# Moving the first work of the attention stage: table loads, first tile's order, value-weight pieces

## The edit

The staging buffers of two key-weight pieces move to an area that the wide query products of head 14 free, and their load waits for these. The row tables are then loaded without the wait on `wk_lo`. In the first batch the rotation of the key rows comes behind the first tile's maximum and exponential, the last two query pieces are both evicted at tile 0, the split of the key rows moves to tile 1, and the value-weight pieces move from tiles 0 to 3 to tiles 2 to 5 (their staging buffers change order).

```diff
--- before.py
+++ after.py
@@ -706,7 +706,7 @@
         heads_of = (lambda t: t.rearrange("p (h d) -> p h d", d=DC))
         wk1 = [heads_of(f16(96 + 8 * k, H * DC)) for k in range(2)]
         wk0 = [[heads_of(wkv[k]) for k in range(2)], [heads_of(f16(68 + 8 * k, 8 * DC)) for k in range(2)]]
-        wkst = [[None, None, f32(88, TOK), f32(92, TOK)], [f32(k, TOK) for k in (128, 132, 176, 180)]]
+        wkst = [[None, None, f32(96, TOK), f32(100, TOK)], [f32(k, TOK) for k in (128, 176, 180, 132)]]
 
         QA_PARTS = [(0, 0), (0, 1), (1, 1), (1, 0)]
         QA = [[[f16(112 + 8 * s + 4 * d + 2 * k, TOK) for k in range(2)] for d in range(2)] for s in range(2)]
@@ -829,11 +829,13 @@
                 e.dma_start(ksin[l], io["ksin"][l]).then_inc(kt_ld[l], 16)
             tables(0)
             e.dma_start(kvst[0], io["ctx"][0, 0]).then_inc(kv_ld[0], 16)
+            e.wait_ge(xc_mm, 90)
+            e.wait_ge(we_lo, 4)
             for n in (2, 3):
                 e.dma_start(wkst[0][n], io["wk"][0, :, n * TOK:(n + 1) * TOK]).then_inc(wk_ld[0], 16)
             e.dma_start(kvst[1], io["ctx"][1, 0]).then_inc(kv_ld[1], 16)
+            tables(1)
             e.wait_ge(wk_lo, 2)
-            tables(1)
             e.wait_ge(y_used, 48)
             for n in range(4):
                 e.dma_start(wkst[1][n], io["wk"][1, :, n * TOK:(n + 1) * TOK]).then_inc(wk_ld[1], 16)
@@ -966,24 +968,26 @@
                     if r in (4, 6) and not first:
                         mean(b * 2 - 1, r // 6)
                     exp_(b * 8 + r, r)
+                    if first and r == 0:
+                        kmul(0, 1)
                     if not (first and r == 0):
                         low(b * 8 + (r - 1), (r - 1) % 4)
                     total(b * 8 + r, r % 2)
-                    if first and r < 2:
-                        start_qa(e, r + 2)
+                    if first and r == 0:
+                        start_qa(e, 2)
+                        start_qa(e, 3)
                     if r in ((2, 3, 4, 5) if first else (0, 1, 4, 5)) and not last:
                         qa(b + 1, 1 - s, (0, 1, 0, 1, 2, 3)[r])
-                    if first and r == 0:
+                    hi(b, r, first)
+                    if first and r == 1:
+                        khi(0, 0, 1)
                         klo(0, 0, 1)
-                    hi(b, r, first)
                     if r in (3, 7) and not first:
                         vals(b * 2 - 2 + r // 4, r // 4, b - 1)
                     if r in (3, 7) and not last:
                         khi(b + 1, 1 - s, r // 7)
-                    if first and r < 4:
-                        wk1(r)
-            kmul(0, 1)
-            khi(0, 0, 1)
+                    if first and 1 < r < 6:
+                        wk1(r - 2)
             batch(0, 0, first=True)
             with e.Fori(0, 7) as i:
                 batch(i * 2 + 1, 1)
```

## The computation

```python
x = x + _xattn(_layernorm(x), ctx_512)          # 16 batches of 64 queries, 512 context rows
x = x + _deltanet(_layernorm(x))
x = x + _mlp(_layernorm(x))

def _xattn(hidden_q, kv_c):                     # H = 16 heads
    q_hk  = (hidden_q @ Wq.T).reshape(B, S, H, K)
    q_big = rope_q(einsum('bshk,hkq->bshq', q_hk, w_kc_q))
    kv_r  = rope_k(kv_c)                        # kv * cos + rotate_half(kv) * sin
    q_r   = einsum('bshq,hqr->bhsr', q_big, W_qr)
    k_r   = einsum('bld,hdr->bhlr', kv_r, W_kr)
    attn  = softmax(einsum('bhsr,bhlr->bhsl', q_r, k_r))
    ctx_c = einsum('bhsl,bld->bhsd', attn, kv_r)
    ctx_lat = einsum('bhsd,hkd->bhsk', ctx_c, w_kc_kv)
    return ctx_lat.transpose(0, 2, 1, 3).reshape(B, S, H * K) @ Wo.T
```

## Where the time went without the edit

| | |
|---|---|
| time before, median of 3 runs | 2543.61 us (2542.12 to 2545.39) |
| the profiled execution: its own time | 2552.1 us |
| the profiled execution: its span | 2550.3 us |
| mean granted TensorE clock | 0.981 |
| PE (TensorE matmul) busy | 2435.4 us, 95% |
| DVE (VectorE) busy | 1528.9 us, 60% |
| ACT (ScalarE) busy | 1031.1 us, 40% |
| POOL (GpSimd) busy | 848.5 us, 33% |
| share of PE in the chain that ended last | 76% |

### Its profile

How to read it: one execution, slowest core, us unless ns; L and a number is a source line. 1 busy time by engine, 2 the same in 40 slices (tenths; PEclk the granted TensorE clock), 3 DMA queues, 4 the chain that set the end, 5 groups by cost and what they waited for, 6 DMA issues and landing times.

```text
span 2550.3 us, 39459 instructions
## 1 busy us (share of the span) xinstructions
PE 2435.4 (95%) x15153; PEld 1171.9 (46%) x15153; DVE 1528.9 (60%) x1897; ACT 1031.1 (40%) x1389; POOL 848.5 (33%) x465
## 2 busy tenths in 40 slices
PE   6999998599999989979999999999998999999999
PEld 2333333355555544435554445555443444444444
DVE  5666667677777721157766666776115446666654
ACT  4212212466666621134335555654113343443422
POOL 4777777466766500020008604553002000000000
PEclk9999999799999999989999999999999999999999
DMA  4111111455555441101113212655112211222721
GB/s 145 36 53 35 52 61 61 120 120 115 115 117 119 99 129 50 50 26 48 54 39 60 58 41 66 128 121 116 58 50 99 83 34 64 77 92 92 262 84 58
DMA packets 293644, 209.56 MB, mean 82 GB/s; under 512 B 241840, under 2 KB 260272, under 8 KB 293296
## 3 DMA queue, kind: packets, MB, share of 16 engines
q1 hardware_dynamic: 275568, 204.91, 29.0%
q0 software_dynamic: 1088, 2.16, 0.5%
q10 hardware_dynamic: 16896, 1.18, 0.4%
HBM read 139.92 MB, written 17.96 MB: 62 GB/s over the span
## 4 chain that ended last, share of the span: by engine, by line
PE 76%; POOL 8%; issue 7%; DVE 6%; ACT 3%; DMA 0%; ACTq 0%; SPq 0%; POOLq 0%; DVEq 0%
PE ps L177 38%; PE ps L1816 17%; PE ps L904 6%; PE ps L889 6%; POOL arena L688 5%; PE ps L1248 3%; PE ps L873 2%; PE ps L919 2%; DVE arena L642 1%; POOL wlo L163 1%; DVE arena L1237 1%; POOL arena L681 1%; PE ps L290 1%; PE ps L527 0%; ACT whi L136 0%
## 5 line engine op out<-in xcount | busy, mean ns | idle before, releaser
L177 PE MATMUL ps<-arena,whi 128*128 128x512 f16 x3584 | 929.6, 382 | 31.8 <-DVE arena L365 19.0
L177 PEld LDWEIGHTS ps<-arena,whi 128*128 128x128 f16 x3584 | 343.4, 98 | 486.1 <-issue 71.0
L177 PE MATMUL ps<-arena,wlo 128*128 128x512 f16 x1792 | 536.5, 381 | 0.0
L1816 PE MATMUL ps<-arena,whi 128*128 128x512 f16 x1344 | 399.7, 379 | 0.0
L177 PEld LDWEIGHTS ps<-arena,wlo 128*128 128x128 f16 x1792 | 176.1, 98 | 214.1 <-issue 4.7
L642 DVE TENSOR_TENSOR arena<-ps,arena 128x1024 f32<-128x1024 f32 x192 | 221.4, 1217 | 86.8 <-PE ps L569 86.8
L688 POOL TENSOR_TENSOR arena<-arena 128x1024 f32<-128x1024 f32 x96 | 225.8, 2374 | 113.9 <-DVE arena L642 113.9
L1816 PE MATMUL ps<-arena,wlo 128*128 128x512 f16 x672 | 254.7, 379 | 0.0
L167 DVE SCALAR_TENSOR_TENSOR wlo<-wst,whi 128x1024 f16<-128x1024 f32 x64 | 80.6, 1259 | 211.7 <-ACT whi L136 211.7
L1816 PEld LDWEIGHTS ps<-arena,whi 128*128 128x128 f16 x1344 | 131.5, 98 | 158.5
L136 ACT ACTIVATE whi<-wst 128x1024 f16<-128x1024 f32 x64 | 67.5, 1055 | 297.4 <-PE ps L177 295.5
(11 more groups left out here) (182 smaller groups left out, 3070.5 us busy)
## 6 DMA issues: line engine op xcount, KB each, us to landing
wst<-wstream SPq DMA_DIRECT2D x112, 512.0 KB, 3.3
arena<-wstream SPq DMA_DIRECT2D x48, 512.0 KB, 3.3
arena<-ctx SPq DMA_DIRECT2D x32, 512.0 KB, 3.9
t_s<-wst SPq DMA_DIRECT2D x56, 128.0 KB, 2.0
arena<-t_s SPq DMA_DIRECT2D x8, 896.0 KB, 8.8
arena<-abstream SPq DMA_DIRECT2D x16, 384.0 KB, 4.3
arena<-xT SPq DMA_DIRECT2D x8, 512.0 KB, 6.8
arena<-xT SPq DMA_DIRECT2D x1, 4096.0 KB, 12.6
```

What stands on the lines that cost most here:

```text
L177: mm = e.matmul(dst[:, c * HALF:(c + 1) * HALF], w, x[:, k0 + k, c * HALF:(c + 1) * HALF], start=(first and k == ks[0] and a == 0), stop=( ...
L1816: mm = e.matmul(bank(p), w[:, s, k * P:(k + 1) * P], forms[name][x][:, k, :], start=(k == 0 and a == 0), stop=(k == 7 and a == 2))
```

## Timing with the edit

Run time stayed within half a per cent, down by 0.29%.

| | before | after |
|---|---|---|
| median of 15 runs | 2545.39 us (2542.12 to 2548.32) | 2537.77 us (2531.64 to 2543.16) |
| ratio | | 0.9971, 95% interval 0.9964 to 0.9979 |
| profiled execution, span | 2550.3 us | 2537.8 us |
| mean granted TensorE clock | 0.981 | 0.984 |
| first score product of the stage to its first value product | 450.91 to 509.26: 58.4 us | 450.07 to 500.84: 50.8 us |

What follows compares the result with a forecast made beforehand. The prediction took TensorE to bound the attention stage, starved at its entrance. Resuming 17 us earlier, less 4 us given back, plus 1 us from the clock, made 14 us: 2529.6 us, range 2524 to 2537 us.

Steps and rivals of the forecast that it cites:

- VectorE's 8.0 us wait for the row tables: At the attention stage's entrance: VectorE stands 8.0 us at the head of its program; the change was to remove this.
- The table load: On ScalarE before the first exponential: a 1.28 us load in the chain, forecast to run during VectorE's rotation instead.
- TensorE's full stretch: Behind 500 us in the attention stage: TensorE is full there, so the whole 14 us gain was to be kept.
- I take off 4 us: In the first batch: 4 us given back for slower tiles 2 to 5, GpSimd's later start and the mean context's wait.
- GpSimd's late rotation: GpSimd's rotation for batch 1: starts behind the later row split and holds tile 3 by about 2 us.
- the transposes: In the first batch: the mean context must wait for them about 1.5 us.
- the 17: At the stage's entrance: TensorE resumes 17 us earlier, with both query pieces evicted by about 458.2 us.
- four pieces of 2.2 us: Value-weight pieces in tiles 2 to 5 of the first batch: each adds about 2.2 us to a tile.
- The second wait of TensorE: TensorE's wait for the next batch's pieces, 5.5 us before: forecast to stay at about 6 us.
- The third term: TensorE's clock, 0.78 from 486.7 to 500 us, may recover sooner and return about 1 us.
- The way to slower that the prediction named: Late value-weight pieces slow tiles 2 to 5 until the 17 us are spent: near 2546 us; slower by over 0.2%: 0.02.

## Review

### Why 7.6 us and not 14

The main cause of the measured gain is the end of VectorE's 8.0 us wait for the row tables: with only the tables loaded early the stretch from the first score product to the first value product fell from 58.4 to 51.3 us, and with the whole change to 50.8 us. The net of all the rest of the change is 0.5 us in that stretch, no more than the 0.7 us by which it differed where the code was the same.

What was right. TensorE was forecast to resume at 458.2 us instead of 475.3; it did at 457.4, in a stage that began 0.8 us earlier, so the lead there was 17.1 us, as forecast. The table load vanished into idle time, and what was gained ahead of TensorE's full stretch was kept: the lead at the first value product, 8.4 us, is the lead at the last group of them.

What was wrong is the term "I take off 4 us" for the value-weight pieces, GpSimd's late rotation and the transposes. With 1 us expected back from the clock, 3 us of the 17 were to be lost; 9.5 us of the 17.1 were. The costs that the prediction itself named come to 12.3 us (four pieces of 2.2 us, 2 us for the rotation, 1.5 us for the transposes), and it gave no reason why only 4 of them should reach the end. What was lost is what the reorder had gained: with the tables alone TensorE resumed 7.0 us earlier in its stage and kept 7.1 us at the first value product; the new order of the first batch (rotation behind the first tile, both query pieces at tile 0, value-weight pieces in tiles 2 to 5) moved the restart forward by another 10.1 us, of which 0.5 us were left. Two things were missed:

1. The four value-weight pieces lie in VectorE's and ScalarE's chain almost whole. Leaving them out took 11.0 us from the stretch, and 8.2 us when compared at the same start of GpSimd's rotation, with the context of batch 1 loaded first (48.0 against 39.8 us). The 2.2 us that the prediction gave a piece was about right (an undisturbed one takes 0.87 us of waiting for ScalarE's half and 1.23 us of splitting); four of them are 8.8 us, and what was wrong is that most of this would not reach the end. In the old order the pieces cost only 4.5 us (51.3 against 46.8 us with the tables early), because there VectorE waits 7.7 us for score products anyhow, ahead of tiles 2 and 4, and two of the pieces lie in these waits. In the new order one of the two waits is gone, and three of the four pieces lie where nothing hides them. That this is why they cost 3.7 us more is read from the traces; no run gave the wait back. The early restart of TensorE is therefore worth most where VectorE has nothing else to do: 7.0 us without the pieces, 0.5 us with them.
2. GpSimd's rotation of the rows of batch 1 was expected late, behind the later row split of batch 0, and to hold tile 3 by about 2 us (ScalarE stood 2.3 us). But it waited until 464.9 us for its context, whose load was issued behind 2 MB of pieces, and what it would do to VectorE was left out. Three of the four splits on VectorE met GpSimd at work on these rows and took 2.75, 2.31 and 2.24 us instead of 1.2. Loading the context first took 2.8 us from the stretch (48.0 us, whole time 0.9955 of before, 95% interval 0.9940 to 0.9970); the first split then took 1.23 us, the next two 2.31 and 2.23 us still.

The two together are the 11.0 us. For the transposes TensorE stood 1.8 us, near the 1.5 us forecast, but as it then stood 3.5 us for VectorE's last piece this set nothing by itself. The second wait of TensorE was called about 6 us, on the ground that tiles 2 and 3 keep their pace, though one of the pieces had been put between them; it was 5.9 us without the pieces and 9.4 us with them. The third term, a return of 1 us by the clock, is not seen: after the new stop of 3.5 us a query group and the score group behind it took 2.27 and 2.74 us, at a granted clock of 0.66 (488.25 to 493.30 us), instead of the 0.86 and 1.47 us of two such groups at 1.00 in the kernel before. Yet this is not what cost most. With TensorE's wait for the last piece moved behind these groups the stretch was 50.1 us, and the 0.7 us less had arisen ahead of that wait; TensorE then stood 2.6 us for VectorE in front of the first value product, so VectorE's chain binds whether TensorE stops or not.

The way to slower that the prediction named (pieces in tiles 2 to 5 hold transposes, mean context and batch 1's scores) is the one that took effect, at 9.5 of its 17 us; the pieces did not land late, though, in the kernel after. Put back into tiles 0 to 3 they were late: ScalarE then stood 6.6 us for them, and the stretch was 51.9 us.

How the slow splits come about, by the trace of the kernel after: a GpSimd operation on 128x1024 elements begins at 464.87 us and takes 2.34 us, so it ends at 467.2 us. The split begun at 465.5 us ends at 468.3 us, 1.1 us behind it, as if it had waited for the other and then run. The second split begins at 475.1 us within a GpSimd operation that ends at 476.4 us, and ends at 477.4 us, again 1.1 us behind. With batch 1's context loaded ahead of the pieces the first split begins at 465.34 us, 0.16 us before a GpSimd operation ends at 465.50, and ends at 466.57, 1.1 us behind; so it took only 1.23 us. The Trainium skill, "SBUF — State Buffer", section "Who interferes with whom", states that a VectorE instruction with two SBUF inputs contends with a GpSimd instruction that reads SBUF, that the port pair they share is an exclusive lock, and that issue order decides which of the two blocks. The split reads two operands in SBUF, and these three ends agree with that.

### What to carry to other kernels

A starved TensorE that resumes ten microseconds earlier is a gain only if the engines that feed it are not themselves the chain: add up what VectorE and ScalarE must still do, in their order, before the next full stretch, and forecast from that sum. Side work is free only where the engine waits for something else; here, as one of two such waits went, the cost of the same side work rose from 4.5 to 8.2 us. So both must be priced together. A load that another engine's next step needs is better issued ahead of bulk loads that are needed later; here that was worth 2.8 us.

### What the runs showed of the hardware

- A VectorE split of 128x1024 elements with both inputs in SBUF took 1.23 us alone. Begun within a GpSimd operation it ended about 1.1 us behind that operation's end, and so took 2.24 to 2.75 us, or 1.23 us where only 0.16 us of the operation were left. GpSimd's operations that began within a split took 3.15 us (one of 128x1024) and 3.47 us (a pair of 128x512, one of which did so), against 2.35 and 2.49 us otherwise.
- The table load of the exponential (1.28 us) ran at 449.7 us, 3.9 us before the exponential and ahead of its wait, as soon as ScalarE had finished its last copy. In the old order it lay in the chain, as ScalarE arrived late. The Trainium skill, "ScalarE: Activation LUTs", section "What ACT_TABLE_LOAD costs", gives about 1283 ns for the load itself, and this trace agrees (1.28 us). It adds a drain of about 1380 ns to each switch; in the kernel before, the copy ahead ended at 467.04 us, the load began at 467.05 us and the exponential followed at 468.35 us, with no such gap on either side, and the measurement decides.
- TensorE's products came back at about half speed after a stop of 9.4 us (score products 2.75 us instead of 1.47; granted clock 0.62 from 470.97 to 478.00 us), and, in the kernel with TensorE's wait moved, also after one of 1.2 us that had stops of 0.9 and 1.8 us ahead of it (2.21 us instead of 0.86 for 24 products; 0.67 from 484.89 to 489.88 us). Half speed is the lower of the clock's two levels, 1.2 instead of 2.4 GHz.
